# A mixture-of-experts layer behind attention: planned VectorE order, two row buffers, moved casts, residual adds on another engine

**Profiler page.** One profiled execution on the slowest core, in us unless ns is written; L12 is line 12 of the kernel. 1 busy time (PEld: TensorE's weight loads), 2 busy tenths in 40 slices (PEclk: granted clock), 3 DMA queues, 4 the chain that ended last, 5 costly groups with the idle time before them and its releaser, 6 DMA issues.

```text
span 1547.6 us, 35039 instructions; the slowest of 8 cores (1512.7 to 1547.6 us)
## 1 busy us (share of the span) xinstructions
PE 1329.1 (86%) x14360; PEld 830.9 (54%) x14360; DVE 492.7 (32%) x1031; ACT 540.4 (35%) x671; POOL 335.1 (22%) x391
## 2 busy tenths in 40 slices
PE   2999978899997777777878729999999979996997
PEld 1445423444444545445545417677777756774775
DVE  3730476872243234435433641111111101110110
ACT  1742533221235667667678502111111111111111
POOL 2340100354000101111011022232332322322321
PEclk9999999999999899888899859999999989998998
DMA  9999999999999999996665994372473693379246
GB/s 208 207 118 110 125 110 110 188 191 112 140 152 111 123 146 145 156 155 107 127 95 112 192 321 130 85 233 53 80 243 61 156 343 81 55 234 291 44 106 193
DMA packets 66459, 230.11 MB, mean 149 GB/s; under 512 B 12992, under 2 KB 14016, under 8 KB 63872
## 3 DMA queue, kind: packets, MB, share of 16 engines
q0 software_dynamic: 53776, 172.55, 66.7%
q1 hardware_dynamic: 12240, 46.93, 9.7%
q10 hardware_dynamic: 288, 8.39, 1.7%
HBM read 520.39 MB, written 109.31 MB: 407 GB/s over the span
## 4 chain that ended last, share of the span: by engine, by line
PE 71%; DMA 10%; DVE 8%; issue 7%; ACT 3%; POOL 0%; DVEq 0%; POOLq 0%; ACTq 0%; SPq 0%
PE PO L695 16%; PE PSQ L677 14%; PE PSQ L360 7%; PE PO L533 6%; PE PSQ L513 5%; DMA accT<-wb,N 5%; PE PO L565 4%; PE PSQ L469 4%; PE PSQ L448 3%; DMA N<-wb,N 2%; PE PSQ L416 2%; PE PSQ L465 2%; PE PSQ L477 2%; PE PSQ L473 2%; DMA N<-aWk 1%
## 5 line engine op out<-in xcount | busy, mean ns | idle before, releaser
L1252 ACT ACTIVATE N<-PSQ 128x1024 bf16<-128x1024 f32 x272 | 267.8, 1027 | 121.8 <-PE PSQ L513 90.0
L1275 ACT ACTIVATE N<-PSQ 128x512 bf16<-128x512 f32 x156 | 93.1, 597 | 506.2 <-PE PSQ L677 506.2
L677 PE MATMUL PSQ<-A,accT 128*128 128x128 bf16 x2688 | 157.8, 222 | 5.2 <-DMA accT<-wb,N 4.2
L677 PEld LDWEIGHTS PSQ<-A,accT 128*128 128x128 bf16 x2688 | 156.0, 99 | 10.4 <-issue 5.9
L695 PE MATMUL PO<-accT,N 128*128 128x512 bf16 x672 | 148.4, 379 | 12.9 <-DMA accT<-wb,N 12.1
L513 PE MATMUL PSQ<-N 64*128 64x128 bf16 x2176 | 127.1, 234 | 31.9 <-issue 22.9
L533 PE MATMUL PO<-accT,N 128*128 128x66 bf16 x2176 | 125.8, 203 | 23.0 <-issue 21.9
L1149 DVE TENSOR_SCALAR N<-PO,N 128x512 f32<-128x512 f32 x78 | 55.0, 746 | 279.2 <-PE PO L695 279.2
L1504 POOL DMA_INDIRECT out<-N x39 | 63.2, 1621 | 353.3 <-DVE N L1149 316.7
L677 PE MATMUL PSQ<-A,N 128*128 128x128 bf16 x2304 | 133.2, 220 | 7.2 <-DMA N<-wb,N 7.2
L695 PE MATMUL PO<-N 128*128 128x512 bf16 x576 | 130.8, 386 | 9.8 <-DMA N<-wb,N 9.8
(11 more groups left out here) (248 smaller groups left out, 1616.6 us busy)
## 6 DMA issues: line engine op xcount, KB each, us to landing
wb<-w POOLq DMA_DIRECT2D x16, 4096.0 KB, 72.7
accT<-x SPq DMA_DIRECT2D x16, 512.0 KB, 10.8
out<-accT SPq DMA_DIRECT2D x16, 512.0 KB, 16.3
A<-out SPq DMA_DIRECT2D x16, 512.0 KB, 11.8
out<-A SPq DMA_DIRECT2D x16, 512.0 KB, 14.7
accT<-wb ACTq DMA_DIRECT2D x1, 4096.0 KB, 15.2
N<-wb ACTq DMA_DIRECT2D x1, 4096.0 KB, 28.8
accT<-wb SPq DMA_DIRECT2D x2, 2048.0 KB, 22.9
```

Source lines behind the costliest of these rows:

```text
L677: ins = pe.matmul(out=QB[n][:, m * 128:(m + 1) * 128], lhsT=W1R[s][:, u:u + 128], rhs=xT[i % 2][:, kc * 128:(kc + 1) * 128], start=(m == 0 ...
L1252: a.activation(out=PT[n % NP], in_=PSQ[:, (n % 2) * 1024:(n % 2) * 1024 + 1024], func=AF.Exp, scale=0.125).then_inc(sm["a_exp"], 1)
L1275: a.activation(out=hidT[i % 2][:, n * 512:(n + 1) * 512], in_=QB[n], func=AF.Silu).then_inc(sm["a_silu"], 1)
```

**Timings so far.**

| what | value |
|---|---|
| time, median of 3 runs | 1552.26 us (1550.68 to 1556.51) |
| profiled execution | 1549.16 us, span of its slowest core 1547.6 us |
| busy in that span | TensorE 1329.1, ScalarE 540.4, VectorE 492.7, GpSimd 335.1 us |
| spans of the eight cores | 1512.7 to 1547.6 us |
| residual add on GpSimd in the attention | 2.344 us each, 14 of them |
| exponential of a step | 1.027 us |
| first product of scaled row and gain on VectorE | 1.445 us (into WSb) |
| cast of 4 MB (written), issue to landing | median 46.9 us between 500 and 1100 us |
| load of the first block's first-layer weights, 4 MB | 15.2 us |

**Task.**

```python
x = x + L0_attn(layernorm(x))                 # linear attention: phi = elu + 1, 16 heads of 64
h = layernorm(x)
h = h + mla(rmsnorm(h, g1))                   # causal softmax attention through a latent of 512
h = h + moe(rmsnorm(h, g2))                   # 8 experts, 1024 -> 2048 -> 1024, silu, top 2 by gate_w
x = x + h
def moe(t):
    top_v, top_i = top_k(t @ gate_w, 2); gates = softmax(top_v)
    return sum over the two experts of gate * (silu(t @ w1[e]) @ w2[e])
```

**Change tried.** The order of tail parts is no longer fixed by hand: a small planner runs when the kernel is built, with a cost for each VectorE job and 0.97 us a step, and gives both the parts of each step (now 1.6 a step at most instead of 1.42) and the order of VectorE's jobs. `XS` gives two row buffers in turn. The residual add moves from GpSimd to VectorE, behind the scaling. Five casts are issued in the attention instead of seven, at earlier steps; the last expert's two are cut into eight pieces behind the token gathers and the first two blocks. The load of `W1R[1]` moves behind the first silu, silu's table is touched ahead, and weights of slot 1 may reach all eight experts.

```diff
-CAST_ORDER = [0, 7, 1, 6, 2, 5, 3, 4]
+CAST_ORDER = [0, 7, 1, 2, 3, 6, 4, 5]
...
+    XS = [stg[:, 2048:4096].bitcast(F32), scrF]
...
-    def tail_order():
-
-        w = []
-        extra = {}
...
-            w.append(("t", t, 0))
-            w.append(("y", t, 0))
-            if t > 0:
-                w.append(("zt", t - 1, 0))
-            w += extra.get((t, 0), [])
-            w.append(("y", t, 1))
-            if t > 0:
-                w.append(("lg", t - 1, 0))
-            w += extra.get((t, 1), [])
-        w += [("zt", NT - 2, 0), ("tab", 2, 3), ("rank", 3, 0), ("lg", NT - 2, 0), ("tl", NT - 1, 0), ("tab", 3, 0), ("tab", 3, 1)]
-        return w + [("yl", NT - 1, 0), ("yl", NT - 1, 1)]
-
-    TI = tail_order()
-    TIDX = {it: i for i, it in enumerate(TI)}
-
...
-        if kind == "zt":
-            return ended[("y", x, 1)] + 6
...
-    RATE = 1.42
-
-    def tail_plan():
-
-        plan, ended = {}, {}
-        i, part, credit = 0, 0, 0.0
-        for n in range(NSTEP):
-            credit = min(credit + RATE, 3.0)
-            while i < len(TI) and credit >= 1.0 and (part > 0 or earliest(TI[i], ended) <= n):
-                plan[n] = plan.get(n, []) + [(TI[i], part)]
...
+    RATE = 1.6
+    STEP = 0.97
+    COST = {"heads": 0.95, "t": 0.75, "tl": 0.6, "y": 0.7, "zt": 0.75, "lg": 0.25, "choose": 2.8, "rank": 2.9,
+            "hot": 1.1, "tab": 0.75, "z": 2.9, "rows": 1.05}
+    MARGIN = 0.5
+
+    def tail_schedule():
+
+        ended, made, ti, plan, order = {}, {}, [], {}, []
+        pending = []
...
+            pending += [("t", t, 0), ("y", t, 0), ("y", t, 1), ("zt", t, 0), ("lg", t, 0)]
+        for g in range(4):
+            pending += [("rank", g, 0)] + [("tab", g, k) for k in range(len(GROUPS[g]))]
+        pending += [("tl", NT - 1, 0), ("yl", NT - 1, 0), ("yl", NT - 1, 1)]
...
+        def after_jobs(it):
+
+            kind, x, y = it
+            if kind == "t":
+                return [("heads", x, 2)]
+            if kind == "tl":
+                return [("heads", x, 1)]
+            if kind == "y":
+                return [("t", x, 0), ("rows", x, 0)]
+            if kind == "yl":
+                return [("tl", x, 0)]
+            if kind == "zt":
+                return [("z", x, 0)]
+            if kind == "lg":
+                return [("zt", x, 0)]
+            if kind == "rank":
+                return [("choose", x, 0)] + ([("hot", GROUPS[x - 1][-1], 1)] if x > 0 else [])
+            return [("hot", GROUPS[x][y], 1)]
+
...
+        def finish(job, now):
+
+            made[job] = now
+            kind, x, y = job
+            if kind == "y" and y == 1:
+                ready[("z", x, 0)] = now + 3.6
+            elif kind == "z" and x + 2 < NT:
+                ready[("rows", x + 2, 0)] = now
+            elif kind == "lg" and x == GROUPS[GROUP_OF[x]][-1]:
+                ready[("choose", GROUP_OF[x], 0)] = now
+            elif kind == "rank":
+                if x == 0 or ("tab", x - 1, len(GROUPS[x - 1]) - 1) in made:
...
+            elif kind == "tab":
+                if y + 1 < len(GROUPS[x]):
...
+        def allowed(job):
+
+            kind, x, y = job
+            if kind == "choose" and x > 0:
+                return ("rank", x - 1, 0) in made
+            if kind == "z" and x >= 3:
+                return ("zt", x - 3, 0) in ended
+            if job in ti:
+                return ti.index(job) == 0 or ti[ti.index(job) - 1] in made
+            return True
+
+        def run_vector(until):
+            nonlocal free
+            while True:
+                can = [(0 if j[0] == "heads" else 1, r, j) for j, r in ready.items() if r <= max(free, 0.0) and allowed(j)]
+                if not can:
+                    later = [r for j, r in ready.items() if allowed(j) and r > free]
+                    if not later or min(later) >= until:
+                        return
+                    free = min(later)
+                    continue
+                if free >= until:
+                    return
+                job = min(can)[2]
+                del ready[job]
+                order.append(job)
+                free += COST[job[0]]
+                finish(job, free)
+
+        def may_start(it, now):
+            if it[0] == "yl" and any(p[0] != "yl" for p in pending):
+                return False
+            if any(p not in ended for p in after_items(it)):
+                return False
+            if any(p not in made or made[p] + MARGIN > now for p in after_jobs(it)):
+                return False
+            return len(ti) < 2 or ti[-2] in made
+
+        part, current, credit = 0, None, 0.0
+        for n in range(NSTEP + 100):
+            now = n * STEP
+            run_vector(now)
+            credit = min(credit + RATE, 3.0) if n < NSTEP - 9 else 8.0
+            at = min(n, NSTEP - 1)
+            while credit >= 1.0:
+                if current is None:
+                    can = [it for it in pending if may_start(it, now)]
+                    if not can:
+                        break
+                    current = min(can, key=lambda it: max(made[p] for p in after_jobs(it)))
+                    pending.remove(current)
+                    ti.append(current)
+                plan[at] = plan.get(at, []) + [(current, part)]
                 credit -= 1.0
                 part += 1
+                if part == PARTS[current[0]]:
+                    ended[current] = n
+                    if current[0] == "yl":
+                        made[current] = now
+                    else:
+                        ready[current] = now + STEP
+                    part, current = 0, None
+            for t, b in HEADS_AT.get(n, []):
+                ready[("heads", t, b)] = now + STEP
+        assert not pending and not ready, (pending, ready)
+        return plan, ti, order, made
+
...
+    HEADS_AT = {}
+    for t in range(NT):
+        for b in range(3):
+            HEADS_AT.setdefault(end_step(t, b), []).append((t, b))
+    PLAN, TI, ORDER, MADE = tail_schedule()
+    TIDX = {it: i for i, it in enumerate(TI)}
+
...
-    SQUARE_AT = {min(ENDED[("y", t, 1)] + 4, NSTEP - 1): t for t in range(NT - 1)}
-    GATE_AT = {min(ENDED[("lg", GROUPS[g][-1], 0)] + 5, NSTEP - 1): g for g in range(4)}
+    SQUARE_AT = {step_after(MADE[("y", t, 1)]): t for t in range(NT - 1)}
+    GATE_AT = {step_after(MADE[("choose", g, 0)] - 1.5): g for g in range(4)}
+    RESIDUAL_AT = {step_after(MADE[("y", t, 1)]): t for t in range(NT - 1)}
...
-            if qt > 0:
-                v.wait_ge(sm["g_res"], qt)
-                v.wait_ge(sm["v_z"], qt)
-            v.tensor_scalar(out=scrF, in0=A4f[:, qt % 4, :], scalar1=mv2[:, 2 * qt:2 * qt + 1],
+            if qt == 0:
+                v.wait_ge(sm["dPad"], 32)
+            if qt >= 2:
+                v.wait_ge(sm["v_sum"], qt - 1)
...
-            v.scalar_tensor_tensor(out=zb[qt % 3], in0=scrF, scalar=sm1[:, 8 + qt % 2:9 + qt % 2], in1=g2b,
+            v.scalar_tensor_tensor(out=zb[qt % 3], in0=XS[qt % 2], scalar=sm1[:, 8 + qt % 2:9 + qt % 2], in1=g2b,
                                    op0=ALU.mult, op1=ALU.mult).then_inc(sm["v_z"], 1)
+            v.tensor_add(out=A4f[:, qt % 4, :], in0=A4f[:, qt % 4, :], in1=XS[qt % 2]).then_inc(sm["v_sum"], 1)
...
-                if x > 0:
-                    expert_input(x - 1)
-                rows_begin(x)
-            if kind == "zt" and x == NT - 2:
-                expert_input(x)
             v.wait_ge(sm["t_ti"], i + 1)
             if kind == "t":
...
-            for t, b in HEADS_AT.get(n, []):
-                heads_out(t, b)
-            for it in ending(n):
-                consume(it)
-
-
-        rows_begin(NT - 1)
+
+        for kind, x, y in ORDER:
+            if kind == "heads":
+                heads_out(x, y)
+            elif kind == "rows":
+                rows_begin(x)
+            elif kind == "z":
+                expert_input(x)
+            elif kind == "choose":
+                choose(x)
+            elif kind == "hot":
+                if y == 0 and x > 0:
+                    g, q = GROUP_OF[x - 1], x - 1 - GROUPS[GROUP_OF[x - 1]][0]
+                    v.wait_ge(sm["t_ti"], TIDX[("tab", g, q)] + 1)
+                table_row(x, y)
+            else:
+                consume((kind, x, y))
+
...
+        v.wait_ge(sm["dOut3"], 16 * 4)
...
                     in_=wb1[0:128, :].rearrange("p (k n) -> p k n", n=ED)).then_inc(sm["dFirst1"], 16)
-        a.wait_ge(sm["dCast7"], 32)
-        a.dma_start(out=W1R[1].rearrange("p (k n) -> p k n", n=ED),
-                    in_=wb1[7 * 128:8 * 128, :].rearrange("p (k n) -> p k n", n=ED)).then_inc(sm["dFirst3"], 16)
...
+        a.activation(out=sqJ[:, 0:1], in_=rs1[:, 0:1], func=AF.Silu)
...
+                if i == 0 and n == 0:
+                    a.wait_ge(sm["dCast7"], 32)
+                    a.dma_start(out=W1R[1].rearrange("p (k n) -> p k n", n=ED),
```

(129 more changed lines are left out.)

**Forecast.** With neither TensorE nor ScalarE full in the attention, it blamed stalls from the order in which VectorE and the planned parts meet. Terms 10 + 8 + 4 + 7 - 5 = 24 us gave 1528 us, between 1502 and 1552 us.

**Outcome.** Slower: a run takes 1.9% more time than it did.

The changed kernel takes 1585.44 us, median of 4 runs (1578.36 to 1645.96), against 1554.38 us for the kernel before in the same jobs. The ratio is 1.0193, with an interval of 1.0127 to 1.0259: about 2% slower. The profiled execution took 1581.6 us, and its slowest core is core 3 again, with a span of 1579.9 us.

What follows compares the result with a forecast made beforehand.

Steps and rivals of the forecast that it cites:

- The stalls of the attention: In the attention steps, TensorE's waits for VectorE and VectorE's wait for GpSimd's residual add were to go: 10 us gained.
- The tail behind the last step: Behind the last attention step, fewer parts were to pile up, with 1.6 parts a step instead of 1.42: 8 us gained.
- the 18 us: The 10 us for attention stalls and the 8 us for the tail behind the last step, taken together.
- The token gather: At the transition to the experts, the gather of 8.79 us was to take about half without casts: 4 us gained.
- Fewer casts beside the attention: In the attention, issue waits for score and weighted products, 44.8 us in all, were to shorten: 7 us, the least certain term.
- 29 us: The four gains of 10, 8, 4 and 7 us together, before the 5 us charged for the pieces.
- the plan's terms: The gains of 10 us from attention stalls and 8 us from the tail behind the last step.
- those of the casts: The gains of 4 us at the token gather and 7 us from fewer casts beside the attention.
- the cost of the pieces: Around the first expert blocks, eight cast pieces queue on GpSimd ahead of blocks 1 and 2's second-layer weights: 5 us lost.
- The prediction's own way to the other side: At blocks 1 and 2, pieces hold back weights by a whole cast, 46.9 us, against 24 us gained: about 1575 us.
- A chance of 0.10: For the whole kernel, the chance given to being slower by over 0.5%; faster by over 0.5% had 0.77.

Runs made afterwards that it cites:

- the cast part alone: The kernel before with only the change's cast part (later W1R[1] load and new slot 1 reach included), old plan, one row buffer, adds on GpSimd: 1597.86 us, ratio 1.026.
- the plan alone: The changed kernel with its cast part undone; planner, two row buffers and residual adds on VectorE stay: 1533.94, 1540.42 and 1556.48 us.

**Why the prediction was wrong.**

The main cause of the slowdown is the last expert's cast, moved as eight pieces into GpSimd's DMA queue at the head of the expert phase. With the pieces left out (expert 5's blocks then take expert 4's weights) and the rest of the change kept, the kernel took 1540.9 us instead of 1585.4 us; with the cast part alone on the old plan it took 1597.9 us, 2.6% above before. TensorE waited 56.9 us for an expert's first-layer weights between 880 and 1010 us on the mean of the eight cores, and 11.4 us without the pieces. The difference, 45.5 us, matches the 45.4 us by which the pieces lengthen the expert phase, counted from its first silu on.

The pieces write 8 MB, at the 120 GB/s that the trace shows between 920 and 960 us, so they need about 70 us of DMA, and a block takes 14.5 us (from 998.73 to 1013.23 us in the chain). The blocks' own fetches, token gathers and output sums leave through the same queue behind them.

Point by point:

- The stalls of the attention, put down to the order of VectorE and the planned parts and taken as 10 us. The waits were there and vanished, 11.1 us for the transposed heads and 4.2 us for the router's scaled rows. But with the plan alone the last exponential starts only 3 to 4 us earlier on the mean of the cores: TensorE's waits without a shown cause, in front of score and weighted products, rose from 43.4 to 51.2 and 51.4 us. The residual adds on VectorE take 1.22 us each, where GpSimd took 2.34 us. What they cost is not shown, as no run puts them back alone; VectorE is busy 62 us of the 100 us from 760 to 860 us.
- The tail behind the last step, taken as 8 us because fewer parts would pile up there. The chain has twelve output products there in both kernels. They take 2.59 and not 4.28 us on core 3, at a granted clock of 1.00 and not 0.60. With the plan alone the stretch from the last exponential to the first silu shrank by 5 us, from 54.1 to 48.7 and 49.5 us. In all the plan alone brought the first silu 8 to 9 us forward, half of the 18 us.
- The token gather was taken to fall by 4 us. It fell from 8.79 to 3.53 us, 5.3 us, and by the casts, as predicted: on the eight cores it takes 3.4 to 3.7 us with the cast part alone and 9.6 to 11.7 us with the plan alone.
- Fewer casts beside the attention were to be worth 7 us, through shorter issue waits. These waits did shorten: on the mean of the cores from 43.4 to 38.5 us with the cast part alone, and from 51 to 37.2 us with it on top of the plan. The gain was larger than the term: with the cast part alone the last exponential starts 11.8 us earlier and the first silu 19 us earlier. Two plain 4 MB copies put beside the attention, between 760 and 860 us on core 3 at a DMA share of 0.40 and a granted clock of 0.91 instead of 0.14 and 0.97, moved the first silu from 893.6 to 914.7 us.
- In all, the front gained 35.6 us where 29 us were predicted. That the two are near is partly luck, as the plan's terms were too large and those of the casts too small.
- The step that failed is the cost of the pieces, charged with 5 us because the wait in front of block 1's second-layer products was only 4.70 us before. That was the latency of a fetch that moves nothing, with the DMA share at 0.22. What had to be counted is all the work ahead of the fetch: a cast took 46.9 us from issue to landing in the trace before, there are two, and before block 5, which needs every cast, there are only five blocks of 14.5 us. That alone leaves 21 us as an estimate (2 x 46.9 less 5 x 14.5), and blocks 1 and 2 stop at their own fetches before. With the pieces left out the expert phase of a mean core is 45.4 us shorter; that is the term, nine times the 5 us.
- The prediction's own way to the other side had the pieces hold back the weights of blocks 1 and 2 by one whole cast, with a time of 1575 us. It named the mechanism, except that these blocks need no new weights: what is held back are fetches that move nothing. It came within 11 us, by luck in part, as it left out 7 us more of gain in front and a second loss of 17 us. A chance of 0.10 was far too low for it.
- This second loss was not in the sum. The experts of the kernel without pieces still take 619.3 us, against 602.2 us before. At block 1 TensorE waits 11.4 us there for the fetch that moves no rows, and 0.1 us in the kernel before; the other 6 us are open. On core 3 this fetch takes 18.9 us, and 23.0 us in the version that put the pieces behind it, beside the two 4 MB loads for the second slot, one of which the change issues only behind the first silu. In the kernel before the same fetch left at 936.5 us, and between 940 and 960 us the DMA share was down to 0.22. With the plan alone, where that load stands in front of the first silu, TensorE waits only 1.8 and 0.8 us there. This points to the moved load, but no run moves it alone.
- The attention's 272 steps begin at 478 us on core 3, and not at about 510 us as the prediction has it; nothing in its sum hangs on that.

Would a finer placing of the pieces have done? Putting block 1's fetches ahead of them left the time at 1588.4 us, with a 49 us wait at block 2 instead. Leaving out the fetches that move nothing gave 1572.5 us and moved the wait to block 5; the expert phase was then still 34.6 us longer than without the pieces. Neither hides the cast's own duration.

The Trainium skill, "DMA: Bandwidth & Descriptors", section "SWDGE vs HWDGE vs iDMA", says that only one software queue is allocated for GpSimd's transfers, and that each DMA engine takes turns between it and the hardware queues. By that a fetch would stand behind earlier pieces and beside the other queues' loads; the traces agree on both: the same empty fetch landed after some 62 us behind four pieces and after 23.0 us behind none.

**What to carry to other kernels.**

A transfer that moves nothing still takes its turn: before work is added to a DMA queue, add up the time of everything ahead of the next transfer that the compute waits for, at the rate that such work shows in the trace (the casts here: 120 GB/s written, with the DMA engines full), and not the latency of the one transfer that is seen waiting. Put background transfers where there is slack to cover them whole. And count what background traffic costs beside compute: here 8 MB of plain copies cost 21 us of attention, and the whole cast part brought the experts 19 us forward, a real gain, but less than the 45 us that the pieces cost where the first blocks wait for them.

**What the runs showed of the hardware that was not expected.**

- An indirect fetch with every row out of bounds took 15.3 to 23.0 us beside two plain 4 MB loads on other queues, with no cast ahead of it, and 4.05 to 5.96 us at a DMA share of 0.22 to 0.28.
- Plain DRAM to DRAM copies, 8 MB in two, that no engine of the attention waits for, delayed the attention by 21 us. Most of that is stalls: TensorE's waits without a shown cause, in front of score and weighted products, are 55.9 us with the copies and 37.7 us without on the mean of the cores, and its last exponential starts 21.9 us later. From 760 to 860 us the granted clock was 0.91 with them and 0.97 without (core 3), and TensorE was busy 82.0 and 90.8 us. Why TensorE stalls more beside DMA traffic that it does not use is open.
